# Scores a chunk ahead behind the outputs, one chunk's turn of n behind the second down product, and GpSimd's zeros behind the scaled query and key weights

## The edit

The scores of chunk 1, 2 and 3 stand directly behind the outputs of the chunk before, ahead of carried and of the turn of the keys. key_values stands at the end of a chunk. Masks on VectorE, and the copies of scores on ScalarE, go one chunk ahead accordingly. The fourth query and key projection comes behind the turn of chunk 1's keys and has bank 1. n of chunk 0 is turned behind the last outputs, n of chunk 2 behind the second down product; the root for chunk 2's n is taken by GpSimd in place of ScalarE. GpSimd's n of chunks 0 and 1 come behind all masks. GpSimd clears w_down's mixed parts and act_mix once w_qk is made.

```diff
-        wo_ps, qk_ps, ssq_ps, o_ps = bank(1), bank(2), bank(2), bank(3)
+        wo_ps, ssq_ps, o_ps = bank(1), bank(2), bank(3)
+
+
+        def qk_ps(c):
+            return bank(2 if c < NC - 1 else 1)
...
         def nT_ps(c):
-            return bank(1 if c < SC else 0)
+            return bank(7 if c == 0 else 0)
...
+            pool.wait_ge(S["w_qk_ok"], 1)
             pool.memset(w_down[:, 2:4, :], 0.0).then_inc(S["down_zero"], 1)
             pool.memset(act_mix[:, :, :], 0.0).then_inc(S["mix_zero"], 1)
...
-            def root_x2_last():
-                c = NC - 1
-                pool.wait_ge(S["x2sqd_ok"], NC)
-                pool.wait_ge(S["x2sqa_ok"], NC)
+            def root_x2(c):
...
             def scale_x2(c):
-                if c < NC - 1:
+                if c < SC:
                     pool.wait_ge(S["x2rs_ok"], c + 1)
                 else:
-                    pool.wait_ge(S["x2rs3_ok"], 1)
+                    pool.wait_ge(S["x2rp_ok"], c - SC + 1)
...
             for c in range(NC):
                 mask(c, 0)
                 mask(c, 1)
-                if c >= 2:
-                    scale_x2(c - 2)
-            scale_x2(NC - 2)
-            root_x2_last()
-            scale_x2(NC - 1)
+            scale_x2(0)
+            scale_x2(1)
+            for c in range(SC, NC):
+                root_x2(c)
+                scale_x2(c)
...
-                pe.matmul(qk_ps, w_qk[:, :, :, :].rearrange("p h a d -> p (h a d)"), xT[:, c, :],
+                if c == NC - 1:
+                    pe.wait_ge(S["dec_ok"], NC)
+                pe.matmul(qk_ps(c), w_qk[:, :, :, :].rearrange("p h a d -> p (h a d)"), xT[:, c, :],
...
                 pe.wait_ge(S["osq_ok"], c + 1)
                 if c == 0:
-                    pe.wait_ge(S["qk_ok"], NC)
+                    pe.wait_ge(S["qk_ok"], NC - 1)
...
             def project_out(c):
                 if c == 0:
                     pe.wait_ge(S["w_o_ok"], 1)
-                    pe.wait_ge(S["dec_ok"], NC)
+                    pe.wait_ge(S["qk_ok"], NC)
                 else:
                     pe.wait_ge(S["x2_ok"], c)
-                if c >= 2:
-                    pe.wait_ge(S["nT_ok"], c - 1)
                 pe.wait_ge(S["og_ok"], c + 1)
...
             def turn_n(c):
                 pe.wait_ge(S["n_ok"], c + 1)
-                if c < SC:
-                    pe.wait_ge(S["x2_ok"], c + 2)
-                else:
+                if c == 0:
+                    pe.wait_ge(S["attd_ok"], HALVES * NC)
+                    pe.wait_ge(S["raw_ok"], HALVES * NC)
+                if c == 1:
                     pe.wait_ge(S["state_ok"], NC)
-                if c >= 1:
+                if c >= 2:
                     pe.wait_ge(S["nT_ok"], c)
...
@@ -693,36 +698,37 @@
             project_qk(1)
             turn_k(0)
             scores(0)
+            key_values(0)
+            decay(2)
+            project_qk(2)
             for c in range(NC):
-                key_values(c)
-                if c == 0:
-                    decay(2)
-                    project_qk(2)
-                if c == NC - 1:
-                    turn_n(0)
                 outputs(c, 0)
                 if c == 0:
                     decay(3)
-                    project_qk(3)
                 outputs(c, 1)
-                carried(c)
-                if c >= 1:
-                    project_out(c - 1)
                 if c < NC - 1:
-                    turn_k(c + 1)
                     scores(c + 1)
                 else:
-                    gate(0)
+                    turn_n(0)
+                carried(c)
+                if c + 1 < NC:
+                    turn_k(c + 1)
+                if c == 0:
+                    project_qk(3)
+                else:
+                    project_out(c - 1)
                 sum_squares(c)
+                if c + 1 < NC:
+                    key_values(c + 1)
+            gate_up(0)
             turn_n(1)
-            up(0)
             gate_up(1)
             project_out(NC - 1)
-            turn_n(NC - 2)
             gate_up(2)
             down(0)
             gate_up(3)
             down(1)
+            turn_n(NC - 2)
             for n in range(4, NC * NI):
                 if n == NI + 1:
                     turn_sign1()
...
             act.wait_ge(S["eps_ok"], 1)
+            copy_scores(0, 0)
+            copy_scores(0, 1)
+            decays(2)
+            decays(3)
             for c in range(NC):
-                copy_scores(c, 0)
-                copy_scores(c, 1)
-                if c == 0:
-                    decays(2)
-                    decays(3)
-                if c >= 1:
-                    root_o(c - 1)
-                if c == NC - 1:
-                    copy_nT(0)
-                if c >= 2:
-                    squares_x2(c - 2)
-                    root_x2(c - 2)
+                if c < NC - 1:
+                    copy_scores(c + 1, 0)
                 square_o(c)
                 if c < NC - 1:
                     copy_k(c + 1)
-            root_o(NC - 1)
-            squares_x2(NC - 2)
-            root_x2(NC - 2)
+                    copy_scores(c + 1, 1)
+                else:
+                    copy_nT(0)
+                root_o(c)
+                if c in (1, 2):
+                    squares_x2(c - 1)
+                    root_x2(c - 1)
             nc.scalar.preload_act_table_set("silu_and_others")
             silu(0)
             silu(1)
-            copy_nT(NC - 2)
+            squares_x2(NC - 2)
             make_sign1()
             squares_x2(NC - 1)
             for n in range(2, NC * NI):
                 silu(n)
+                if n == NI:
+                    copy_nT(NC - 2)
...
             prepare_o()
+            mask(0, 0)
+            mask(0, 1)
+            make_state(0)
+            scale_qk(2)
+            prepare_mlp()
             for c in range(NC):
-                mask(c, 0)
-                mask(c, 1)
-                make_state(c)
                 if c >= 1:
                     normed(c - 1)
-                if c == 0:
-                    scale_qk(2)
-                    scale_qk(3)
-                    prepare_mlp()
+                if c < NC - 1:
+                    mask(c + 1, 0)
+                    mask(c + 1, 1)
                 gated(c)
                 if c >= 1:
                     residual(c - 1)
+                if c == 0:
+                    scale_qk(3)
+                if c < NC - 1:
+                    make_state(c + 1)
+                if c >= 1:
                     squares_x2(c - 1)
             dve.wait_ge(S["nT_pe"], 2)
             dve.tensor_copy(nT[:, 1, :], nT_ps(1)).then_inc(S["nT_ok"], 1)
```

More of the change, by code:

```diff
@@ L206, in gla_block_and_binary_ffn @@
                      "kT_pe", "keT_ok", "s_pe", "attd_ok", "raw_ok", "attp_ok", "kv_pe", "carry_ok", "state_ok", "o_pe", "osq_ok", "ogs_ok", "ssq_pe",
-                     "oln_ok", "ors_ok", "og_ok", "wo_pe", "x2_ok", "x2sqd_ok", "x2sqa_ok", "x2ln_ok", "x2ve_ok", "x2rs_ok", "x2rs3_ok", "n_ok",
+                     "oln_ok", "ors_ok", "og_ok", "wo_pe", "x2_ok", "x2sqd_ok", "x2sqa_ok", "x2ln_ok", "x2ve_ok", "x2rs_ok", "x2rp_ok", "n_ok",
                      "xx2_ok", "nT_pe", "nT_ok"):
@@ L329, in mask @@
                 ins.then_inc(S["attp_ok"], 1)
-            def root_x2_last():
-                c = NC - 1
-                pool.wait_ge(S["x2sqd_ok"], NC)
-                pool.wait_ge(S["x2sqa_ok"], NC)
+            def root_x2(c):
+                pool.wait_ge(S["x2sqd_ok"], c + 1)
+                pool.wait_ge(S["x2sqa_ok"], c + 1)
                 pool.tensor_scalar(x2_ve[:, ctiles(c)], x2_ssq[:, ctiles(c)], 1.0 / D, RMS_EPS, ALU.mult, ALU.add)\
                     .then_inc(S["x2ve_ok"], 1)
-                pool.wait_ge(S["x2ve_ok"], 1)
+                pool.wait_ge(S["x2ve_ok"], c - SC + 1)
                 pool.tensor_tensor(x2_rs[:, ctiles(c)], x2_ve[:, ctiles(c)], minus_half[:, :], ALU.pow)\
-                    .then_inc(S["x2rs3_ok"], 1)
+                    .then_inc(S["x2rp_ok"], 1)
             def scale_x2(c):
-                if c < NC - 1:
+                if c < SC:
                     pool.wait_ge(S["x2rs_ok"], c + 1)
                 else:
-                    pool.wait_ge(S["x2rs3_ok"], 1)
+                    pool.wait_ge(S["x2rp_ok"], c - SC + 1)
                 if c >= 2:
@@ L1043, in scale_qk @@
                 dve.tensor_tensor(qk[:, c, :].rearrange("p (t u) -> p t u", u=P),
-                                  qk_ps.rearrange("p (t u) -> p t u", u=P), d3, ALU.mult).then_inc(S["qk_ok"], 1)
+                                  qk_ps(c).rearrange("p (t u) -> p t u", u=P), d3, ALU.mult).then_inc(S["qk_ok"], 1)
                 if c >= 1:
```

## The program it belongs to

```python
h = _rms(x, attn_norm_w)
q, k, v = (h @ Wq, h @ Wk, h @ Wv)
glog = jax.nn.log_sigmoid(h @ Wgk1 @ Wgk2 + bgk2) / 16
o = _gla_chunk(q, k, v, glog, 4)             # scores, mask, A @ v, plus the state carried over
g_out = h @ Wg
o = _rms(o, gnorm_w) * silu(g_out)           # RMS within each of the 4 heads
x2 = o @ Wo + x
n = _rms(x2, mlp_norm_w)
a = x2 + silu(n @ W_gate) * (n @ W_up) @ W_down
x = _layernorm(x + a)
bw = mean(abs(w), axis=1) * sign(w)          # for w1 and for w2
y = gelu(x @ bw1.T + b1) @ bw2.T + b2
out = _layernorm(x + y)
```

## Baseline

| what | value |
|---|---|
| time, median of 3 runs | 113.04 us (112.98 to 113.09) |
| the profiled execution's own time | 113.05 us |
| its span in the trace | 111.3 us |
| TensorE matmuls busy, instructions | 104.7 us (94%), 807 |
| VectorE, ScalarE, GpSimd busy | 80.1, 65.0, 41.8 us |
| granted clock of TensorE | full speed in all 40 slices |
| TensorE busy in 22 to 33 us | 11.00 of 11.00 us |
| TensorE busy in 33 to 39 us | 5.76 of 6.00 us |
| TensorE busy in 39 to 45 us | 5.80 of 6.00 us |
| TensorE busy in 45 to 56.3 us | 11.07 of 11.30 us |
| TensorE busy in 56.3 to 75 us | 18.70 of 18.70 us |
| wait of the third gate for ScalarE's silu, at 54.26 us | 0.23 us |
| w_qk made on VectorE; VectorE's next idle time | 14.2 us; 2.27 us |
| transfers of keys (k_up): first issue, from issue to landing | 23.75 us, 2.0 us |

### One profiled run, no edit

One profiled execution on the slowest core, in us unless ns is written; L12 is line 12 of the kernel. 1 busy time (PEld: TensorE's weight loads), 2 busy tenths in 40 slices (PEclk: granted clock), 3 DMA queues, 4 the chain that ended last, 5 costly groups with the idle time before them and its releaser, 6 DMA issues.

```text
span 111.3 us, 2359 instructions
## 1 busy us (share of the span) xinstructions
PE 104.7 (94%) x807; PEld 78.9 (71%) x807; DVE 80.1 (72%) x277; ACT 65.0 (58%) x128; POOL 41.8 (38%) x77
## 2 busy tenths in 40 slices
PE   6999899999999999999999999999999999999940
PEld 6967379676567677864458676557679999999930
DVE  2988919997594949664579776496898475656881
ACT  4754678873384695939963272345477756555350
POOL 6676300005031243332149956044246463030570
PEclk9999999999999999999999999999999999999999
DMA  2975620001211000000000000000000000303015
GB/s 59 276 180 163 170 69 0 0 10 43 51 26 24 3 0 6 0 0 0 6 0 3 0 3 0 6 0 0 0 0 0 0 0 6 94 0 94 0 36 155
DMA packets 7660, 4.12 MB, mean 37 GB/s; under 512 B 1889, under 2 KB 7201, under 8 KB 7649
## 3 DMA queue, kind: packets, MB, share of 16 engines
q1 hardware_dynamic: 6896, 3.77, 12.7%
q10 hardware_dynamic: 752, 0.21, 0.8%
HBM read 2.54 MB, written 1.05 MB: 32 GB/s over the span
## 4 chain that ended last, share of the span: by engine, by line
PE 73%; DVE 12%; POOL 5%; ACT 4%; issue 3%; POOLq 1%; DVEq 0%; ACTq 0%
PE banks L603 10%; PE banks L642 10%; PE banks L568 9%; PE banks L576 5%; PE banks L497 4%; PE banks L419 4%; PE banks L435 4%; PE banks L628 3%; PE banks L630 3%; POOL x_rs L317 3%; PE banks L445 3%; PE banks L474 3%; PE banks L527 2%; DVE att L1060 2%; DVE xh L1008 2%
## 5 line engine op out<-in xcount | busy, mean ns | idle before, releaser
L897 ACT ACTIVATE hid<-banks,b_col,alpha 128x512 f32<-128x512 f32 x16 | 12.2, 776 | 7.6 <-PE banks L630 7.6
L327 POOL TENSOR_SCALAR_AFFINE_SELECT att<-att 128x256 f32<-128x256 f32 x16 | 5.9, 407 | 25.0 <-ACT att L817 25.0
L642 PEld LDWEIGHTS banks<-bin2T,hid 128*128 128x128 f32 x96 | 12.4, 191 | 0.9
L642 PE MATMUL banks<-bin2T,hid 128*128 128x128 f32 x96 | 12.6, 275 | 0.0
L603 PEld LDWEIGHTS banks<-w_down,act_T 128*128 128x128 f32 x64 | 8.2, 191 | 4.1 <-issue 3.2
L380 POOL TENSOR_TENSOR ln_rs<-ln_ve,minus_half 128x1 f32<-128x1 f32 (+1 forms) x7 | 5.3, 754 | 11.9 <-DVE ln_ve L1261 11.8
L862 ACT ACTIVATE gate_s<-banks 128x512 f32<-128x512 f32 x8 | 4.7, 596 | 8.6 <-PE banks L568 8.6
L1198 DVE TENSOR_TENSOR act_T<-banks,gate_s 128x512 f32<-128x512 f32 x8 | 5.4, 689 | 5.9 <-PE banks L576 3.4
L376 POOL TENSOR_TENSOR k_up<-qk,b_row 128x128 f32<-128x128 f32 x16 | 7.0, 467 | 5.4 <-DVE qk L1233 5.4
L603 PE MATMUL banks<-w_down,act_T 128*128 128x128 f32 x64 | 8.6, 278 | 0.0
L568 PE MATMUL banks<-nT,w_gu 128*128 128x512 f32 x16 | 8.2, 593 | 0.0
(11 more groups left out here) (157 smaller groups left out, 256.3 us busy)
## 6 DMA issues: line engine op xcount, KB each, us to landing
xs<-_attn_hidden_states_dram SPq DMA_DIRECT2D x8, 128.0 KB, 3.1
out_dram<-xh SPq DMA_DIRECT2D x3, 256.0 KB, 2.3
w_in<-in_L_ffn_w_dram SPq DMA_DIRECT2D x2, 256.0 KB, 3.6
k_up<-qk SPq DMA_DIRECT2D x12, 32.0 KB, 2.0
out_dram<-xh SPq DMA_DIRECT2D x3, 64.0 KB, 2.2
gu_in<-in_L_attn_W_gate_dram SPq DMA_DIRECT2D x1, 176.0 KB, 3.2
gu_in<-in_L_attn_W_up_dram SPq DMA_DIRECT2D x1, 176.0 KB, 3.1
w_down<-in_L_attn_W_down_dram SPq DMA_DIRECT2D x2, 64.0 KB, 2.5
```

What stands on the lines that cost most here:

```text
L327: ins = pool.affine_select(out=part, in_=part, compare_op=ALU.is_ge, fill=0.0, base=0, pattern=[[0, TB], [1, P]], channel_multiplier=-1)
L642: ins = pe.matmul(ffn_ps(c, t), hid[:, n % 4, cols(t)], bin2T[:, j, :], start=(j == 0 and t == 0), stop=(j == NF - 1), skip_group_check=True)
L897: act.activation(hid[:, n % 4, :], hid_ps[n % 3], ACT.Gelu, bias=b1_col[:, j:j + 1], scale=alpha1[:, j:j + 1]).then_inc(S["hid_ok"], 1)
```

## Forecast, written ahead of the run

TensorE was taken to bound the kernel where the change acts. The terms 0.45 + 0.54 + 0.44 + 0.23 = 1.7 us take 113.04 to 111.3 us, range 110.7 to 112.4.

## Timing with the edit

Change in run time: -2.5%.

The kernel after takes 110.23 us (median of 4 runs, 110.14 to 110.43) against 113.06 us for the kernel before on the same chip: a ratio of 0.9749, with a 95% interval from 0.9734 to 0.9763.

A forecast was written before the change was run, and what follows sets the result against it.

The forecast's parts named there:

- the four places that the forecast named: Waits at the kernel's head 0.45 us, shape changes in chunks 0.54, idle in two chunks' windows 0.44, third gate's wait 0.23.
- The head: Start of the kernel: with GpSimd's clears held back, scaling of x's fourth part ends earlier and TensorE gains 0.45 us.
- the chunks' waits: Two chunks of attention: with masks and copies a chunk ahead, TensorE's idle 0.24 and 0.20 us should go.
- The change of shapes: Three chunks: scores directly behind outputs saves one of two partial-to-full changes, 0.18 us each, 0.54 us in all.
- The third gate: End of attention: moving chunk 2's squares and root off ScalarE ahead of the first silu removes a 0.23 us wait.
- The way to slower: Chunk 1's scores wait 1.5 us for key transfers, ScalarE delays masks 0.4 us in two chunks: 113.6 us; slower 0.05.

## Looking back

### Why the prediction was wrong

The forecast was 111.3 us, a gain of 1.7, and the kernel gained 2.83 us to 110.23. The direction held, and TensorE gained time at each of the four places that the forecast named; the sizes of the waits were too small, and for one wait the reason given was not needed.

**The main cause of the outcome.** TensorE was the limit and got its work sooner. In the three chunks of attention it gained 1.59 us: about 1.0 us because its waits for masks went, 0.6 us because scores stand directly behind outputs. The head gave 0.61 us, the stretch before the first down product 0.55, and one small wait behind it 0.07. These four are the whole 2.82 us of the two chains of waits. That more time for the masks closes such a wait was run by itself: the kernel before, with only project_out put behind scores and VectorE's masks ahead of residual, took 0.59 us less (0.35 to 0.82), and of the two pauses inside outputs the second closed (one row of 1.01 us). That the first pause went in the kernel after for the same reason is read from the rows, not run alone.

**The step that failed: pricing a wait by the idle time that the profile draws.** The forecast counted 0.44 us for the chunks' waits, the idle share of two stretches of six microseconds. The waits were worth about 1.0 us. Where TensorE paused between the two halves of outputs, the profile showed 0.12 us, but from the start of outputs to the start of what follows it took 1.34 us against 1.01 without a pause, 0.33 us, in two chunks; the waits just ahead of outputs make up the rest. Waits put into the kernel after showed the same: with the second half of outputs made to wait for VectorE's state in three chunks, the three waits were drawn as 0.28 to 0.29 us of idle each, made TensorE's work 0.48 us later each, and the kernel 1.5 us slower. About 0.2 us of each such wait is not drawn as idle. In the first of the three, about 0.14 us is drawn as busy, because the matmul before the wait is drawn to its modelled end (32.89 us), though the next would have started within it (at about 32.75). The rest, about 0.07 us, lies behind the wait: the second half takes 0.57 us from its start to the start of the scores (33.18 to 33.75), against half of 1.01. The Trainium skill has the mechanism, on "TensorE: Matmul & The Clock Gate", "Step-by-step: what each phase is for": the drain of one matmul overlaps the fill of the next, so that only an isolated one pays for it. The runs fit that; how the 0.2 us divide between the drain and the weight load was not measured.

**The head: right mechanism, a quarter too small.** The forecast said that GpSimd's clearing slows VectorE's scaling of x and that 0.45 us would come back. The scaling went from 1.65 to 0.88 us and the turns start 0.61 us sooner; the clears held back alone, in the kernel before, gave 0.66 us (0.41 to 0.91), and the turns came 0.63 us sooner behind the gate product ahead of them. The miss is the same as above: 0.46 us was the idle as drawn.

**The change of shapes: right.** The forecast counted 0.54 us for three changes from partial shapes (a part of the array's rows or columns) to full ones. With the scores put back behind the turn of the keys, and all else as after, what follows them took 0.19 or 0.20 us more in each of three chunks, 0.59 us, and the kernel lost 0.74 us.

**The third gate: the wait went, and the reason given was not needed.** The forecast said that the gate's 0.23 us would go because the squares and the root of chunk 2 leave ScalarE ahead of its table load. The stretch gained 0.55 us: the pieces of work in it add up to 7.49 us, as they now take, so before it held 0.31 us of pause and 0.24 us in the third gate's product, 1.10 us instead of 0.86, beside the moved turn. This is 0.32 us more than was drawn, and the runs do not divide it. With the root back on ScalarE, and GpSimd's n held so that it could not collide, the kernel took 110.38 us, ratio 0.9755 against 0.9749, and the third gate's product took 0.98 us: of the 0.55 us only 0.12 came back. So the order on TensorE is enough for the rest. The first gate product (0.86 us) now stands behind sum_squares, and chunk 2's turn (0.44 us) has left, so ScalarE has 0.42 us more between sum_squares and the third gate. The rows agree: from the end of sum_squares to the end of the first silu is 4.51 us in the kernel before and in the one with the root back and GpSimd held (49.61 to 54.12, 46.54 to 51.05), while the work of TensorE in between is 4.35 us in the first and 4.77 in the second. This does not make the forecast's reason false: taking 1.2 us off ScalarE's list would, by the same rows, have closed a pause of 0.31 us in the old order too. So the runs show that the new order closes nearly all of the wait with the root still on ScalarE; that the root's move would have closed it in the old order is worked out from rows and was not run.

**What the root's move was worth.** Putting it back without holding GpSimd cost 0.64 us, through a collision that the forecast had not seen: GpSimd's n beside VectorE's product of two SBUF tiles, 1.46 us in place of 0.69. That the move kept these two apart was luck.

**The way to slower** did not come. The forecast feared that scores of chunk 1, wanted 1.5 us earlier, would wait for the transfers of keys, and that ScalarE would delay the masks. These scores started at 28.11 us without a wait, 1.7 us sooner than before, counted from the first key_values (4.64 us behind it, 6.36 before). The four transfers were issued from 23.1 to 25.0 us and took 2.0 us each, so they had landed by about 27.0. Outputs shows no pause in any of the three chunks, so the masks came in time too.

### What to carry to other kernels

Where TensorE is otherwise solid, price each of its waits by the distance between the starts of the work on both sides, against the same work where it runs without a pause, and not by the idle time drawn: here a wait shown as 0.29 us cost 0.48, and one shown as 0.12 us cost 0.33. To give a helper engine more time, put independent matmuls between producing and consuming work, and set partial shapes next to each other so that their changes are paid once. Before crediting a moved instruction with a wait that vanished, put it back alone: here a neighbour's move was enough to close the wait but for 0.12 us, and what the moved instruction was worth, 0.64 us, came from keeping two other engines apart.

### What the runs showed of the hardware that was not expected

Going to partial shapes and back to full ones cost 0.15 to 0.20 us, which the chain shows on whatever came next: 0.19 to 0.20 us behind scores, 0.15 for the turn of n behind outputs (0.59 against 0.44). And two partial shapes of different kinds side by side (32 columns, then 16 rows) cost no more than one change: scores took 1.10 us behind outputs and behind the turn of the keys alike. The Trainium skill, "TensorEngine Tiling (Array Packing)", "Key Properties", says that changing the tiling mode drains TensorE. The trace agrees in that the change costs time, the numbers above; the drain by itself is not seen in it.

VectorE lost time to GpSimd in two forms: the scaling of four tiles took 1.65 us beside two clears, of 0.31 and 0.95 us, and 0.88 alone, and a product of two SBUF tiles took 1.46 us beside GpSimd's product of 1.04 us and 0.69 alone. The Trainium skill, "SBUF — State Buffer", "SBUF: two separate sides", describes a port pair that GpSimd and VectorE hold by turns, each for a whole instruction, among others where VectorE has two inputs in SBUF and GpSimd reads SBUF. The second case agrees, since GpSimd's product began first (49.22 and 49.34 us) and VectorE's ended 0.54 us after GpSimd's end (50.80 and 50.26 us), most of the 0.69 us that it takes alone. On the clock: TensorE was granted full speed in all 40 slices in both kernels, so nothing of the gain is the clock's.
